# A recommendation tower on one core: a new order of TensorE's work, and features laid feature by feature

### Which function is being tuned?

```python
e = jnp.stack([tbl_0[ids[:, 0]], tbl_1[ids[:, 1]], ..., tbl_25[ids[:, 25]]], axis=1)   # 512 x 26 x 128
combined = jnp.concatenate([e, r_dense_x[:, None, :]], axis=1)
interact = jnp.einsum('bfd,bgd->bfg', combined, combined)
z = interact[:, _TRIU_I, _TRIU_J]                      # 512 x 351
h = jnp.concatenate([z, r_dense_x], axis=1)            # 512 x 479
h = jnp.maximum(h @ W_top1 + b_top1, 0.0)              # 479 -> 512
h = jnp.maximum(h @ W_top2 + b_top2, 0.0)              # 512 -> 256
y = h @ W_top3                                         # 256 -> 1
```

### What does the change do?

- `feats_t` is laid out as features x tiles x sub-tiles x group in place of tiles x sub-tiles x group x features: one feature's samples stand in a row, and one sample's 27 features stand 512 numbers (2 KB) apart. The gathers' index lists are ordered in the same way, feature by feature. The dense rows are loaded straight into their slot of `feats_t`, so ScalarE's copy of them is gone, and the first layer reads them from there with a step of 4 numbers.
- TensorE multiplies rounds 0 to 6 after the look-ups and runs tile 0's layers; after that each round's products follow its transposes at once (no round ahead), and tile t's layers lie between the rounds of tile t + 1, tile 2's all ahead of the last round.
- The last round is handled gather by gather: each of its four gathers has a semaphore, a PSUM slot, and a copy (ScalarE and VectorE in turn); the products follow behind all four transposes. Eight transposes of the identity (`keep_warm`) stand ahead of it.
- All other block copies are ScalarE's.

```diff
--- before.py
+++ after.py
@@ -41,9 +41,9 @@
...
-AHEAD = 2
 W1_AFTER = 4
 WARM = 16
+WAIT_WARM = 8
 
 
 def tower(nc, ids, hot_ids, dense, hot_tables, table_rows, w1, b1, w2, b2, w3, out):
@@ -73,9 +73,7 @@
         rows_at = sb("rows_at", [P, GATHERS], i32)
         emb = sb("emb", [P, GATHERS, DIM])
 
-        feats_t = sb("feats_t", [P, TILES, SUB, GROUP, FEATS])
-
-        dense_sb = sb("dense_sb", [P, TILES, GROUP, SUB])
+        feats_t = sb("feats_t", [P, FEATS, TILES, SUB, GROUP])
...
-        dense_placed = sem("dense_placed")
...
+        last_rows_in = [sem(f"last_rows_in{n}") for n in range(BLOCK)]
+        last_blocks_up = sem("last_blocks_up")
+        dve_last_blocks, act_last_blocks = sem("dve_last_blocks"), sem("act_last_blocks")
...
-        def on_act(r):
-
-            return r < EARLY or r % 2 == 1
-
-        def act_done(r):
-            return sum(on_act(q) for q in range(r + 1))
-
-        def dve_done(r):
-            return r + 1 - act_done(r)
-
         def block(r):
             t, q = divmod(r, TILE_ROUNDS)
-            dst = feats_t[:, t, ROUND * q:ROUND * (q + 1), :, 0:COLD].rearrange("d j s f -> d (j s) f")
-            return dst, block_ps[r % 2][:, :].rearrange("d (b f) -> d b f", f=COLD)
+            samples = feats_t[:, 0:COLD, t, ROUND * q:ROUND * (q + 1), :]
+            return (samples.rearrange("d f (n j) s -> d n f (j s)", n=BLOCK),
+                    block_ps[r % 2][:, :].rearrange("d (n f b) -> d n f b", n=BLOCK, f=COLD))
+
+
+        last_block_ps = [block_ps[0], block_ps[1], gram_ps[TILES % 2][:, 0, :], gram_ps[TILES % 2][:, 1, :]]
+
+        def last_block(n):
+            j = ROUND * (TILE_ROUNDS - 1) + (ROUND // BLOCK) * n
+            dst = feats_t[:, 0:COLD, TILES - 1, j:j + ROUND // BLOCK, :].rearrange("d f j s -> d f (j s)")
+            return dst, last_block_ps[n][:, 0:P].rearrange("d (f b) -> d f b", f=COLD)
+
+        def dense_of(t):
+            return feats_t[:, DENSE_SLOT, t, :, :].rearrange("d j s -> d s j")
 
         def grams(t, first, last):
             whole = gram_ps[t % 2][:, :, 0:HALF_SUB * FEATS].rearrange("p h (j g) -> p g h j", g=FEATS)
@@ -174,7 +176,7 @@
...
-            sp.dma_start(dense_sb[:, :, :, :], dense).then_inc(dense_in, 16)
+            sp.dma_start(feats_t[:, DENSE_SLOT, :, :, :].rearrange("d t j s -> d (t j s)"), dense).then_inc(dense_in, 16)
...
-                ).then_inc(rows_in[k // BLOCK], 16)
+                ).then_inc(rows_in[k // BLOCK] if k < GATHERS - BLOCK else last_rows_in[k % BLOCK], 16)
 
         @engines.vector
         def _(dve):
@@ -243,10 +245,6 @@
                 low_part(j)
                 onehots(j, range(HALF, DVE_LOOKS))
 
-            def empty_block(r):
-                dve.wait_ge(blocks_up, r + 1)
-                nc.vector.tensor_copy(*block(r)).then_inc(dve_blocks, 1)
-
...
-            for r in range(ROUNDS):
-                t, q = divmod(r, TILE_ROUNDS)
-                ahead = r + AHEAD
-                if EARLY <= ahead < ROUNDS and not on_act(ahead):
-                    empty_block(ahead)
-                if q == TILE_ROUNDS - 1:
-                    turn(t)
-                if q == TILE_ROUNDS - 1 and 0 < t < LAST:
-                    layer3(t - 1)
+            for t in range(LAST):
+                turn(t)
+                layer3(t)
+            for n in range(1, BLOCK, 2):
+                dve.wait_ge(last_blocks_up, n + 1)
+                nc.vector.tensor_copy(*last_block(n)).then_inc(dve_last_blocks, 1)
+            turn(LAST)
             dve.wait_ge(turned_ready, 2 * TILES)
             nc.vector.tensor_copy(*pairs_of(1, 2)).then_inc(last_packed[1], 1)
             dve.wait_ge(last_back_up, 2)
             nc.vector.tensor_copy(pairs_t[0:CHUNK, 1, :], last_back_ps[1]).then_inc(last_pairs_ready[1], 1)
-            layer3(LAST - 1)
             layer3(LAST)
 
         @engines.scalar
@@ -309,7 +304,7 @@
 
             def empty_look(j):
                 act.wait_ge(looked_up, j + 1)
-                dst = feats_t[:, :, :, :, COLD + j].rearrange("d t j s -> d (t j s)")
+                dst = feats_t[:, COLD + j, :, :, :].rearrange("d t j s -> d (t j s)")
                 nc.scalar.copy(dst, look_ps[j % BUFS]).then_inc(look_emptied, 1)
 
             def empty_block(r):
@@ -325,10 +320,6 @@
                 high_part(j)
                 empty_look(j - 1)
                 onehots(j)
-                if j == 1:
-                    act.wait_ge(dense_in, 16)
-                    nc.scalar.copy(feats_t[:, :, :, :, DENSE_SLOT],
-                                   dense_sb[:, :, :, :].rearrange("d t s j -> d t j s")).then_inc(dense_placed, 1)
                 if j - 1 in TURN_AFTER:
                     empty_block(TURN_AFTER[j - 1])
             empty_look(HOT - 1)
@@ -355,17 +346,23 @@
                                          ).then_inc(h1_ready, 1)
 
             act.wait_ge(biases_in, 16 * 3)
-            for r in range(ROUNDS):
-                t, q = divmod(r, TILE_ROUNDS)
-                ahead = r + AHEAD
-                if EARLY <= ahead < ROUNDS and on_act(ahead):
-                    empty_block(ahead)
-                if q == 0 and t > 0:
-                    pack(t - 1)
-                if q == 1 and t > 0:
-                    back(t - 1)
-                if q == 2 and t > 0:
-                    layer1(t - 1)
+            pack(0)
+            back(0)
+            empty_block(EARLY)
+            layer1(0)
+            for t in range(1, LAST):
+                r = TILE_ROUNDS * (t + 1)
+                pack(t)
+                empty_block(r)
+                empty_block(r + 1)
+                back(t)
+                layer1(t)
+                empty_block(r + 2)
+                if t < LAST - 1:
+                    empty_block(r + 3)
+            for n in range(0, BLOCK, 2):
+                act.wait_ge(last_blocks_up, n + 1)
+                nc.scalar.copy(*last_block(n)).then_inc(act_last_blocks, 1)
 
...
-            act.wait_ge(h2_up, LAST)
             for n in range(N1):
                 act.wait_ge(last_h1_up, n + 1)
                 nc.scalar.activation(h1[:, n, :], last_h1_ps[n], ACT.Relu,
@@ -419,30 +415,31 @@
             def turn_block(r):
                 pe.wait_ge(rows_in[r], 16 * BLOCK)
                 if r >= 2:
-                    if on_act(r - 2):
-                        pe.wait_ge(act_blocks, act_done(r - 2))
-                    else:
-                        pe.wait_ge(dve_blocks, dve_done(r - 2))
+                    pe.wait_ge(act_blocks, r - 1)
                 for n in range(BLOCK):
                     last = nc.tensor.transpose(block_ps[r % 2][:, P * n:P * (n + 1)], emb[:, BLOCK * r + n, :],
                                                ident[:, :])
                 last.then_inc(blocks_up, 1)
 
+            def products(t, js):
+                for j in js:
+                    half, i = divmod(j, HALF_SUB)
+                    for s in range(GROUP):
+                        one = feats_t[:, :, t, j, s]
+                        last = nc.tensor.matmul(gram_ps[t % 2][SUB * s:SUB * s + FEATS, half, FEATS * i:FEATS * (i + 1)],
+                                                one, one, start=True, stop=True)
+                return last
+
             def gram_round(r):
                 t, q = divmod(r, TILE_ROUNDS)
-                if on_act(r):
-                    pe.wait_ge(act_blocks, act_done(r))
-                else:
-                    pe.wait_ge(dve_blocks, dve_done(r))
+                pe.wait_ge(act_blocks, r + 1)
                 if q == 0 and t >= 2:
                     pe.wait_ge(turned_ready, 2 * (t - 1))
-                for k in range(ROUND):
-                    half, i = divmod(ROUND * q + k, HALF_SUB)
-                    for s in range(GROUP):
-                        one = feats_t[:, t, ROUND * q + k, s, :]
-                        last = nc.tensor.matmul(gram_ps[t % 2][SUB * s:SUB * s + FEATS, half, FEATS * i:FEATS * (i + 1)],
-                                                one, one, start=True, stop=True)
-                last.then_inc(grams_up, 1)
+                products(t, range(ROUND * q, ROUND * (q + 1))).then_inc(grams_up, 1)
+
+            def keep_warm(times):
+                for k in range(times):
+                    nc.tensor.transpose(back_ps[:, k % BLOCK, :], ident[:, :], ident[:, :])
 
             def back(t):
                 pe.wait_ge(packed, t + 1)
@@ -459,7 +456,7 @@
                 pe.wait_ge(pairs_ready, t + 1)
                 for n in range(N1):
                     nc.tensor.matmul(h1_ps[n], w1_sb[:, PAIR_CHUNKS, P * n:P * (n + 1)],
-                                     dense_sb[:, t, :, :], start=(n % 2 == 0), stop=False, skip_group_check=True)
+                                     dense_of(t), start=(n % 2 == 0), stop=False, skip_group_check=True)
                     for c in range(PAIR_CHUNKS):
                         up = nc.tensor.matmul(h1_ps[n], w1_sb[0:CHUNK, c, P * n:P * (n + 1)],
```

(69 more changed lines are left out.)

### Where does the old version spend its time?

One profiled execution on the slowest core, in us unless ns is written; L12 is line 12 of the kernel. 1 busy time (PEld: TensorE's weight loads), 2 busy tenths in 40 slices (PEclk: granted clock), 3 DMA queues, 4 the chain that ended last, 5 costly groups with the idle time before them and its releaser, 6 DMA issues.

```text
span 115.9 us, 3290 instructions
## 1 busy us (share of the span) xinstructions
PE 93.6 (81%) x1436; PEld 77.2 (67%) x1436; DVE 54.4 (47%) x114; ACT 51.9 (45%) x81; POOL 69.8 (60%) x70
## 2 busy tenths in 40 slices
PE   4769979999999997976559999372999709996990
PEld 4658756887868874755448997251998407984980
DVE  3299949989999989500140206300203700025202
ACT  4083897789987988741023043030023202134130
POOL 2177878787777877777677677677777730000000
PEclk9999999999999999999955899999589995999999
DMA  2899674998999683122122212112112110000000
GB/s 65 244 362 337 208 221 164 240 341 273 218 326 354 238 320 118 48 59 59 51 58 61 51 45 72 47 51 68 50 47 66 51 47 6 0 6 0 0 0 1
DMA packets 6670, 14.40 MB, mean 124 GB/s; under 512 B 1920, under 2 KB 2176, under 8 KB 6656
## 3 DMA queue, kind: packets, MB, share of 16 engines
q1 hardware_dynamic: 4464, 9.74, 25.9%
q0 software_dynamic: 2048, 4.20, 13.3%
q10 hardware_dynamic: 144, 0.26, 1.1%
HBM read 14.19 MB, written 0.00 MB: 122 GB/s over the span
## 4 chain that ended last, share of the span: by engine, by line
POOL 58%; issue 17%; PE 13%; DMA 6%; DVE 3%; POOLq 1%; DVEq 0%
POOL emb L202 58%; DMA ids_sb<-ids 4%; PE gram_ps L519 2%; DMA emb<-table_rows,rows_at 2%; PE gram_ps L443 2%; PE mlp_ps L474 2%; PE mlp_ps L525 2%; PE back_ps L464 1%; PE mlp_ps L464 1%; POOLq L53 1%; PE block_ps L427 1%; PE back_ps L452 1%; DVE turned L254 1%; PE mlp_ps L461 1%; DVE turned L256 0%
## 5 line engine op out<-in xcount | busy, mean ns | idle before, releaser
L202 POOL DMA_INDIRECT emb<-table_rows,rows_at x64 | 69.2, 1081 | 23.2 <-issue 19.2
L223 DVE TENSOR_SCALAR onehot<-hot_ids_all,row_of 128x512 fp32r<-128x512 int32 x70 | 28.8, 480 | 0.2 <-DMA hot_ids_all<-hot_ids 0.2
L399 PE MATMUL gram_ps<-onehot,table_hi 128*128 128x512 f32 x80 | 23.4, 414 | 2.1 <-ACT table_hi L320 1.5
L409 PE MATMUL gram_ps<-onehot,table_lo 128*128 128x512 f32 x80 | 22.5, 404 | 0.3
L254 DVE STREAM_TRANSPOSE turned<-gram_ps 128x672 f32<-128x672 f32 x4 | 3.5, 884 | 33.8 <-PE gram_ps L443 33.8
L427 PE MATMUL block_ps<-ident,emb 128*128 128x128 f32 x64 | 11.3, 305 | 9.6 <-DMA emb<-table_rows,rows_at 9.6
L399 PEld LDWEIGHTS gram_ps<-onehot,table_hi 128*128 128x128 f32 x80 | 14.9, 195 | 6.2 <-ACT table_hi L320 1.9
L409 PEld LDWEIGHTS gram_ps<-onehot,table_lo 128*128 128x128 f32 x80 | 15.2, 195 | 4.7 <-DVE table_lo L231 1.6
L443 PE MATMUL gram_ps<-feats_t 128*27 128x27 f32 x1024 | 14.4, 202 | 4.8 <-issue 3.8
L443 PEld LDWEIGHTS gram_ps<-feats_t 128*27 128x27 f32 x1024 | 11.9, 113 | 8.5 <-issue 6.4
L427 PEld LDWEIGHTS block_ps<-ident,emb 128*128 128x128 f32 x64 | 8.4, 156 | 11.8 <-DMA emb<-table_rows,rows_at 10.8
(11 more groups left out here) (50 smaller groups left out, 74.1 us busy)
## 6 DMA issues: line engine op xcount, KB each, us to landing
table<-tbl SPq DMA_DIRECT2D x9, 512.0 KB, 4.0
hot_ids_all<-hot_ids SPq DMA_DIRECT2D x9, 256.0 KB, 5.5
emb<-table_rows,rows_at POOLq DMA_INDIRECT x64, 3.8
w_sb<-w SPq DMA_DIRECT2D x4, 256.0 KB, 5.3
table<-tbl SPq DMA_DIRECT2D x2, 256.0 KB, 4.9
w_sb<-w SPq DMA_DIRECT2D x1, 512.0 KB, 4.9
hot_ids_all<-hot_ids ACTq DMA_DIRECT2D x1, 256.0 KB, 4.5
dense_sb<-dense SPq DMA_DIRECT2D x1, 256.0 KB, 6.5
```

The lines of the kernel that those rows point to most:

```text
L202: nc.gpsimd.indirect_dma_start(emb[:, k, :], None, table_rows, bass.IndirectOffsetOnAxis(ap=rows_at[:, k:k + 1], axis=0),).then_inc(rows_i ...
L223: nc.vector.tensor_scalar(onehot[v][:, c, :], hot_ids_all[:, j, :], row_of[:, c:c + 1], None, ALU.is_equal).then_inc(dve_onehots, 1)
L399: nc.tensor.matmul(look_ps[v], table_hi[v][:, c, :], onehot[v][:, c, :], start=(c == 0), stop=False)
L409: last = nc.tensor.matmul(look_ps[v], table_lo[v][:, c, :], onehot[v][:, c, :], start=False, stop=(c == LOOKS - 1))
```

### What were the times without the change?

| what | us |
|---|---|
| median of 3 runs (lowest to highest) | 117.86 (117.46 to 118.77) |
| the profiled execution's own time | 117.69 |
| its span, from the first to the last instruction | 115.9 |
| TensorE busy (share of the span) | 93.6 (81%) |
| GpSimd busy | 69.8 (60%) |
| VectorE busy | 54.4 (47%) |
| ScalarE busy | 51.9 (45%) |
| share of GpSimd in the chain that ended last | 58% |

### What was predicted before the run?

GpSimd's gathers and the 20.5 us after the last landing were taken to set the end; 6.7 and 1.97 us saved (8.7 together), less 1 and 0.3, gave 117.86 - 7.4 = 110.4 us, between 107.8 and 114.0.

### Did it help?

New time over old: 1.179, so slower.

The changed kernel takes 137.33 us (median; 136.82 to 141.11) against 117.87 us before: slower, a ratio of 1.179 (95% interval 1.172 to 1.186). One run of 141.11 us was disturbed and stands outside the ratio.

A forecast was written before the change was run, and what follows sets the result against it.

The forecast's parts named there:

- a gain of 7.4 us: Whole kernel: 8.7 us saved behind the last gather's landing, less 1 us for TensorE and 0.3 us for far-apart reads.
- Far-apart reads of the products: TensorE's products reading columns 2 KB apart: 0.3 us added, after ScalarE's copies with far-apart writes, 1.22 against 0.61 us.
- this rival, products three times as long and 127 us: Strided reads take products from 0.84 to 2.5 us a round, 27 us over 16 rounds, some 17 absorbed; slower: 0.07.
- The gathers are left alone, and their pace does not change: GpSimd's gathers: unchanged at 0.95 us plus 0.30 us of issue, 1.25 us each, so the gain must come behind them.
- Tile 2's layers fit ahead of the last landing, with TensorE 1 us late: Between the landings of round 13 and the last: 10.2 us of moved work plus warming transposes in 10 us, 1 us late.
- Layer 2 of tile 2, 1.97 us, leaves the tail: The 20.5 us behind the last gather's landing: tile 2's second layer moves ahead of it, saving 1.97 us.
- only 1.5 us lie between the last landing and the last turn: From last gather's landing to last tile's turn: one transpose, products and hand-overs, about 1.5 us for 8.19, saving 6.7 us.

### Why was the prediction wrong?

The forecast was 110.4 us, between 107.8 and 114.0, a gain of 7.4 us; the kernel took 137.33 us, 19.5 us more than before.

The main cause: the new layout puts a sample's 27 features exactly 2 KB apart, and TensorE's products, which read them as weights and as moving operand, then take 2.34 us a round instead of 0.91 (means of the last nine rounds, 21.05 / 9 and 8.23 / 9). TensorE now sets the end, and these nine rounds grew by 12.8 us while the span grew by 19.9 us. With the old layout put back under the new order, a round took 0.74 to 0.97 us and the kernel 117.5 to 126.8 us. With four unused numbers behind each feature's row (2064 bytes in place of 2048) and nothing else changed, a round took 1.10 us and the kernel 125.4 us (one run); of the 12.2 us between the two spans the nine rounds are 11.1. It is not the clock: the changed kernel's rounds took 2.14 to 2.61 us where the granted clock was 1.00 (2.4 GHz), and 2.09 and 2.41 us where it was 0.50 (1.2 GHz). With the layout alone, in the old order, the kernel took 132.5 us, but there GpSimd's gathers still set the end and most of the loss came through them: their last rows landed 9.0 us later.

1. *Far-apart reads of the products were priced at 0.3 us.* This is the step that failed: measured, they added 18.0 us to TensorE's busy time between the first products and the last turn. The 0.3 us stood for the whole kernel and were taken from ScalarE's scattered copies (1.22 against 0.61 us). But that ratio of two would add 0.84 us to each of the 16 rounds; the forecast counted less than one of them, and gave no reason why the others should be hidden. There was no row for a far-apart read on TensorE, so the factor itself was unknown. The forecast did name this rival, products three times as long and 127 us, with 7% for a slower kernel; they came out 2.6 times as long, and the kernel at 137.3 us. Its sum held 27 us for the products, of which some 17 would be absorbed; the products grew by 18.0 us, and TensorE's idle time between them gave back only 3.8 us, since waits for ScalarE took the place of waits for rows. (The forecast's own sum, 117.86 - 7.4, is 110.46 us and not 110.4.)

2. *Reads of far-apart numbers as such.* The first layer's reads of the dense rows, now with a step of 16 bytes, took longer too: two instructions of 128 columns took 0.46 us in the chain against 0.22 us side by side. The Trainium skill ("SBUF — State Buffer", section "Door 1: The DMA port swizzle") states that memory is read in 16-byte lines and that each access to a new line pays; the two rows agree with it. But with 2064 bytes between the features every number stands in a line of its own as well, and a round took 1.10 us, not 2.34. So that rule can account for no more than 0.25 us of a round (1.10 against 0.85 with the old layout), or 0.36 where both had a granted clock of 1.00 (1.10 against 0.74), and the remaining 1.24 us come with the distance of 2048 bytes. The two rows, after and before:

```profile
113.57 0.46 PE mlp_ps L458 x2
```

```profile
100.27 0.22 PE mlp_ps L461 x2
```

3. *The gathers are left alone, and their pace does not change.* This failed too, and the products started 3.85 us later. The look-ups' copies became contiguous (587 instead of 1216 ns) and the dense copy went, so ScalarE was sooner done; VectorE's busy time between 10 and 20 us rose from 8.45 to 9.53 us, and the fifth gather's issue on GpSimd grew from 2.02 to 3.30 us. The twelfth gather began at 25.46 instead of 22.94 us, its rows took 7.18 us to land, and TensorE stood 5.0 us for them. With 2064 bytes between the features and ScalarE's look-up copies and the dense copy done twice, the fifth issue was back at 2.02 us, the products started at 51.03 us, and the kernel took 121.8 us, against 125.4 us (one run, at another time) without the doubling. So ScalarE's load brings the delay, the copies and the direct load of the dense rows not told apart. That VectorE's denser work is what holds GpSimd is argued: over eight traces the fifth issue took 1.33 us where VectorE was busy for 7.99 and 8.13 of those 10 us, 2.02 us at 8.45 and 9.04, and 3.30 to 3.60 us at 9.53 to 9.77. The Trainium skill ("SBUF — State Buffer", section "SBUF: two separate sides") names a lock between VectorE and GpSimd's writing of descriptors; these numbers fit it, but no run shows the lock itself. The fifth gather's issue, after and before:

```profile
11.52 3.30 POOL L204 DMA_INDIRECT emb<-table_rows,rows_at  x1 [0.30 <-issue]
```

```profile
11.16 2.02 POOL L202 DMA_INDIRECT emb<-table_rows,rows_at  x1 [0.30 <-issue]
```

4. *Tile 2's layers fit ahead of the last landing, with TensorE 1 us late.* This failed even with the old layout put back: round 14's products began at 104.75 us, though GpSimd was done with issuing the last gather at 93.05 us. The forecast counted TensorE's work (about 10 us in a window of 10 us) but not its waits. With no round transposed ahead, TensorE stood for VectorE's turn and ScalarE's packing before the first block copy of each of the last two tiles (2.5 and 3.0 us; 6.1 us for all block copies), and for issue among the first seven rounds (5.9 us, where the kernel before had 3.8). Doing that block copy ahead of the packing brought the new order with the old layout to 113.4 us, 2.9% under the kernel before. The changed kernel has the waits for block copies too (5.6 us): they took up most of the 8.6 us that TensorE had waited for rows, the room that the forecast meant to fill.

5. *Layer 2 of tile 2, 1.97 us, leaves the tail, and only 1.5 us lie between the last landing and the last turn.* The first part was right in the main: from the last turn to the end the changed kernel took 10.6 against 12.2 us; the slower reads of the dense rows took part of the gain back. The second did not come to the test in the changed kernel, since the last rows had landed long before TensorE came to them: from the last transposes (122.18 us) to the turn (125.17) it took 2.99 us, of which the slow products are 2.29. With the old layout and the block copy ahead of the packing it was 1.26 us (99.71 to 100.97).

### What carries over to other kernels?

When a change turns an operand's layout, price the reads of the busiest engine first, for weights and moving operand apart and for every round; where no row shows the new distance, run one product at it before counting any gain. Where a sample is read across rows of 2 KB, try a few unused numbers behind each row: four of them took the time from 137.3 to 125.4 us here. When the same change is tried alone, look at its chain before calling its time a confirmation: the layout by itself cost 13 us and more, but most of that came through the gathers. And when work is put in the order in which data land, check on each of the other engines' in-order lists what stands ahead of the copy that the next product waits for.

### What did the runs show of the hardware?

Beside products that read 2 KB apart, other engines were slow too, and four unused numbers behind each row (2064 bytes) cured that also: ScalarE's copy of the pairs took 2.42 and 2.62 us against 0.48 us, VectorE's add of layer 2's bias up to 2.68 us against 0.42 us.

```profile
96.05 2.61 PE L429 MATMUL gram_ps<-feats_t 128*27 128x27 f32 x64
...
96.15 2.68 DVE L260 TENSOR_TENSOR h<-mlp_ps,b_sb 128x256 f32<-128x256 f32 x1 [14.67 <-PE mlp_ps L471]
```

These rows of the changed kernel's timeline are to be set beside those with 2064 bytes, where the same add runs beside products:

```profile
91.38 1.15 PE L431 MATMUL gram_ps<-feats_all 128*27 128x27 f32 x64
...
91.48 0.42 DVE L262 TENSOR_TENSOR h<-mlp_ps,b_sb 128x256 f32<-128x256 f32 x1 [11.70 <-PE mlp_ps L473]
```

The Trainium skill ("SBUF — State Buffer", section "SBUF: two separate sides") states that TensorE and ScalarE never wait for another engine there; the 2.62 us against 0.48 us differ from that, and the measurement decides. That copy reads PSUM; ScalarE's packing of the pairs, which reads and writes SBUF, took 1.42 us beside such products against 0.78 us away from them.

The slow reads did not lengthen the first seven rounds, which run back to back: with 2048 bytes between the features they ran from 56.01 to 68.2 us and with 2064 bytes from 55.40 to 67.6 us, 12.2 us each, both at a granted clock of 1.00 (2.4 GHz). With the old layout under the new order they ran from 51.52 to 64.1 us (12.6 us, at a mean granted clock of 0.65, between the two levels). Here are 128 instructions of the changed kernel and then of the old layout:

```profile
63.29 2.96 PE L429 MATMUL gram_ps<-feats_t 128*27 128x27 f32 x128 [0.34 <-issue]
```

```profile
59.56 1.97 PE L435 MATMUL gram_ps<-feats_t 128*27 128x27 f32 x128 [1.76 <-issue]
```

Busy and idle together are 3.30 and 3.73 us. The idle part is time in which TensorE waited for nothing that the profile shows, and in this stretch the slower reads took its place; in the single rounds between other work they came on top.
